# One decoder layer: exp scores and row selections move into a shared pool of six PSUM banks; scaling moves to ScalarE

### What does this kernel compute?

```python
q, k, v = x @ Wq.T, x @ Wk.T, x @ Wv.T          # q: 4 groups x 8 heads x 8; k, v: 8 heads x 8
probs = softmax(einsum('bsqhd,bthd->bqhst', qh, kh) / sqrt(8))
a_dot = einsum('bqhst,bthd->bsqhd', probs, vh)
a_mem = elu(q) @ memory / (elu(q) @ memory_norm)  # per query group
x = layernorm(x + a_dot * (1 - w) + a_mem * w)    # w = sigmoid(memory_weight)
energy = (ctx @ xWq.T + bq) @ (ctx @ xWk.T + bk).T
x = layernorm(x + softmax(energy) applied to x)   # einsum('bln,bmn->blm')
y = relu(x @ w_up + b_up + x @ up_a @ up_b)       # w_up, w_down: 4-bit integers times scales
x = layernorm(x + y @ w_down + b_down + y @ dn_a @ dn_b)
```

### What was edited?

1. `exp_pair` is gone. The shared pool grows from four banks to six, and each half of an exp sub-step, and each half of an `rq`, draws its own bank from it by `claim`, released by the exponential (or the copy) of that half.
2. Normalising `ln1` and `ln2` moves from VectorE to ScalarE, as `x * rstd + shift`; GpSimd also computes `shift = -mean * rstd` (two more small operations). Scaling `energy` by the reciprocal of its sum moves from VectorE to ScalarE as a stage `xattn` of its own.
3. The scratch has term and depth exchanged, and a part is written to all its terms by one DMA whose source is repeated: per batch 5 DMAs for q and 3 for k. SP's stages `qw` and `kw` are split by part, and `fetchk` is a stage apart from `fetch`.
4. In `down` the products of `y_hi` with high and low weights become one matmul of 512 columns over `dn_both`, into the two halves of the bank; VectorE adds the second half in one more instruction.
5. Five small loads move from ScalarE's queue to SP's; the filler transposes at the start are 14 instead of 10.
6. All five order lists and `BANK_ORDER` are new.

```diff
-    EXP_PAIRS, MAX_PAIRS, SHARED_BANKS = 1, 1, 4
+    MAX_PAIRS, SHARED_BANKS = 1, 6
-    q_scratch = nc.dram_tensor("q_scratch", [B, G * HP * HH, TERMS, DH, S], bf16, kind="Internal").ap()
+    q_scratch = nc.dram_tensor("q_scratch", [B, G * HP * HH, DH, TERMS, S], bf16, kind="Internal").ap()
...
+            "exp": lambda n: (sems["probs_ready"], HH * (n[0] * SUB + n[1]) + n[2] + 1),
+            "rq": lambda n: (sems["rq_high"], 1) if n == (0, 1) else (sems["rq_low"], max(2 * n[0] + n[1], 1)),
...
+            elif key[0] == "exp":
+                in_turn += [("exp", (*key[1], hh)) for hh in range(HH)]
...
                 if stage == "qw":
+                    b, part = n
+                    sp.wait_ge((sems["q_high"], sems["q_mid"], sems["q_low"])[part], b + 1)
+                    to = q_scratch[b].rearrange("(c h) d n t -> c (h d) n t", c=CC)
+                    copies = len(range(TERMS)[Q_TERMS[part]])
...
+                            sp.dma_start(to[c, :, Q_TERMS[part]],
+                                         q_parts[:, part, c, :].unsqueeze(1).broadcast_to([P, copies, S]))\
...
             def inverse_root(i, b):
                 step(pool.tensor_scalar(rstd[:, i, b], moments[:, i, b, :, 1:2], EPS, 1.0, ALU.add, ALU.mult))
+                pool.tensor_scalar(shift[:, i, b], moments[:, i, b, :, 0:1], -1.0, None, ALU.mult)\
+                    .then_inc(shift_ready[i], 1)
                 pool.tensor_tensor(rstd[:, i, b], rstd[:, i, b], half[:, :, :], ALU.pow).then_inc(rstd_ready[i], 1)
+                pool.tensor_tensor(shift[:, i, b], shift[:, i, b], rstd[:, i, b], ALU.mult).then_inc(shift_ready[i], 1)
...
+            def normalise(to, src, done, i, b):            # on ScalarE; VectorE's is removed
+                act.wait_ge(rstd_ready[i], b + 1)
+                act.wait_ge(shift_ready[i], 2 * (b + 1))
+                for t in range(ST):
+                    act.activation(to[:, t], src[:, t], ACT.Identity, scale=rstd[:, i, b, t], bias=shift[:, i, b, t])\
+                        .then_inc(done, 1)
...
+                if stage == "xattn":
+                    act.wait_ge(sems["energy_rec"], n + 1)
+                    for t in range(ST):
+                        act.activation(energy[:, t], energy[:, t], ACT.Copy, scale=energy_stat[:, n, 2, t:t + 1])\
...
-                    for t in range(ST):
-                        dve.tensor_scalar(energy[:, t], energy[:, t], energy_stat[:, n, 2, t:t + 1], None, ALU.mult)\
...
                     for hh in range(HH):
-                        if k >= EXP_PAIRS:
-                            pe.wait_ge(sems["probs_ready"], HH * (k - EXP_PAIRS) + hh + 1)
+                        ps, _ = claim("exp", (u, i, hh))
...
-                        for m, (yy, w) in enumerate(((y_hi, dn_hi), (y_hi, dn_lo), (y_lo, dn_hi))):
-                            last = pe.matmul(ps[:, 0:D], yy[:, f, t * P:(t + 1) * P], w[:, f, :],
-                                             start=(f, m) == (0, 0), stop=(f, m) == (FC - 1, 2))
+                        if f > 0:
+                            pe.matmul(ps[:, 0:D], y_lo[:, f, t * P:(t + 1) * P], dn_both[:, f, 0], start=False, stop=False)
+                        last = pe.matmul(ps[:, :], y_hi[:, f, t * P:(t + 1) * P],
+                                         dn_both[:, f].rearrange("p k d -> p (k d)"), start=f == 0, stop=f == FC - 1)
...
-                    dve.tensor_tensor(pre3[:, t], ps[:, 0:D], x2b[:, t], ALU.add).then_inc(sems["down_added"], 1)
+                    step(dve.tensor_tensor(pre3[:, t], ps[:, 0:D], x2b[:, t], ALU.add))
+                    dve.tensor_tensor(pre3[:, t], ps[:, D:2 * D], pre3[:, t], ALU.add).then_inc(sems["down_added"], 1)
```

More of the change, by code:

```diff
@@ L30 @@
 """
-PE_ORDER = """
[L33 to L47, removed]
@@ L53 @@
-<cross:3 cross:3 <down:2.0 down:2.0 <down:2.1 x2T:3 down:2.1 <up:3.0 up:3.0 <up:3.1 up:3.1 <up:3.2 up:3.2 <up:3.3
-up:3.3 <down:3.0 <down:3.1 down:3.0 down:3.1
+BANK_ORDER = """
[3 rows of a table added]
+"""
+BANK_ORDER = """
[5 rows of a table added]
+"""
+BANK_ORDER = """
[5 rows of a table added]
+"""
+PE_ORDER = """
+wkvT:0 xT:0 kv:0 wqT:0 <q:0 q:0 xwT:0 ctxT:0 ctxT:1 rk:0 rq:0 rq:1 rq:2 max:0.0 xq:0 xT:1 max:0.1 mem:0.0 kv:1
+max:0.2 xk:0 mem:0.1 max:0.3 <q:1 rq:3 max:1.0 vt:0 q:1 xT:2 max:1.1 energy:0 loraT:0 max:1.2 maxT:0 loraT:1 loraT:2
+energy:1 max:1.3 kv:2 xq:1 max:2.0 xT:3 exp:0.0 max:2.1 vt:1 maxT:1 up_l:0 exp:0.1 max:2.2 exp:0.2 exp:0.3 max:2.3
@@ L76 @@
-max:6.2 dn_l:2 max:6.3 q:3 max:7.0 spread:0 max:7.1 spread:1 max:7.2 kv:3 max:7.3 sigma:3 dn_w:1 max:8.0 up_w:2
-max:8.1 ln1_stats:0 max:8.2 dn_l:3 ln1:0 max:8.3 dn_w:2 max:9.0 mem:3.0 max:9.1 cross:0 max:9.2 ln2_stats:0 max:9.3
-mem:3.1 max:10.0 ln2:0 max:10.1 up_w:3 max:10.2 dn_w:3 max:10.3 x2T:0 max:11.0 xattnT:3 max:11.1 spread:2 max:11.2
-spread:3 max:11.3 max:12.0 ln1_stats:1 max:12.1 max:12.2 ln1:1 max:12.3 max:13.0 max:13.1 max:13.2 max:13.3 down:0.0
-max:14.0 cross:1 ln2_stats:1 max:14.1 down:0.1 ln3_stats:0 ln2:1 max:14.2 max:14.3 x2T:1 spread:4 max:15.0 spread:5
@@ L81 @@
-max:15.1 max:15.2 ln1_stats:2 max:15.3 ln1:2 cross:2 ln2_stats:2 ln2:2 x2T:2 spread:6 spread:7 ln1_stats:3 down:1.0
-down:1.1 ln1:3 ln3_stats:1 cross:3 ln2_stats:3 ln2:3 x2T:3 down:2.0 down:2.1 ln3_stats:2 up:3.0 up:3.1 up:3.2 up:3.3
-down:3.0 down:3.1 ln3:3
+mix:0 kv:0 q:0 rk:0 mem_rhs:0 rq:0 sigma:0 max:0.0 max:0.1 mem:0.0 max:0.2 max:0.3 kv:1 max:1.0 mem:0.1 max:1.1 q:1
+max:1.2 energy:0 max:1.3 sigma:1 max:2.0 energy:1 max:2.1 xattnT:0 max:2.2 up_l:0 max:2.3 kv:2 max:3.0 up_l:1
+mem:1.0 max:3.1 mem:1.1 xattnT:1 max:3.2 dn_l:0 max:3.3 up_l:2 max:4.0 up_l:3 max:4.1 q:2 max:4.2 sigma:2 max:4.3
@@ new lines @@
+up_w:0 max:5.0 mem:2.0 max:5.1 mem:2.1 max:5.2 up_w:1 max:5.3 energy:2 dn_l:1 max:6.0 xattnT:2 spread:0 max:6.1 q:3
+max:6.2 sigma:3 energy:3 max:6.3 kv:3 max:7.0 spread:1 max:7.1 dn_w:0 max:7.2 ln1_stats:0 max:7.3 mem:3.0 dn_l:2
+max:8.0 up_w:2 max:8.1 up_w:3 max:8.2 mem:3.1 max:8.3 cross:0 xattnT:3 max:9.0 ln2_stats:0 max:9.1 dn_l:3 max:9.2
+dn_w:1 max:9.3 dn_w:2 max:10.0 max:10.1 x2T:0 max:10.2 dn_w:3 spread:2 max:10.3 spread:3 max:11.0 max:11.1
+ln1_stats:1 max:11.2 max:11.3 max:12.0 max:12.1 max:12.2 max:12.3 down:0.0 max:13.0 cross:1 max:13.1 max:13.2
@@ L93 @@
+mem:3.0 max:7.3 max:8.3 ln2_stats:0 max:9.3 max:10.3 ln1_stats:1 up:0.0 up:0.1 up:0.2 max:11.3 up:0.3 ln2:0 max:12.3
+mem:3.1 max:13.3 ln2_stats:1 max:14.3 ln1_stats:2 ln3_stats:0 up:1.0 ln3:0 up:1.1 max:15.3 up:1.2 up:1.3 ln2:1
+ln2_stats:2 ln1_stats:3 ln2:2 up:2.0 up:2.1 ln3_stats:1 up:2.2 up:2.3 ln2_stats:3 ln3:1 ln3_stats:2 ln3:2 ln3:3
+ln2:3 ln3_stats:3
 """
 SP_ORDER = """
[L96 to L97 removed]
@@ L605, in _ @@
                         .then_inc(sems["xT_ready"], 1)
[L606 removed]
+                if stage == "mix":
                     act.wait_ge(sems["ld_weight"], 16)
@@ L729, in _ @@
                         .then_inc(sems["avT_ready"], 1)
+                if stage == "ln1":
+                    if n == 0:
+                        act.wait_ge(sems["sigma_ready"], B)
+                    if n >= 1:
+                        act.wait_ge(sems["cross_added"], n)
+                    normalise(x1, pre, sems["x1_ready"], 0, n)
+                if stage == "ln2":
+                    if n == 0:
+                        act.wait_ge(sems["q_low"], B)
+                    if n >= 1:
+                        act.wait_ge(sems["x2b_ready"], n)
+                        in_bank(act, "x2T", n - 1)
+                    normalise(x2, pre, sems["x2_ready"], 1, n)
                 if stage == "x1T":
```

224 lines of the change are left out of this document (114 added, 110 removed), and 22 rows, old and new, of the table BANK_ORDER.

### Where does the old version spend its time?

The page is one execution under the profiler, slowest core; times in us unless marked ns, Lnnn a source line. Parts: engine busy times, 40 slices in busy tenths (PEclk is TensorE's granted clock), DMA queues, the critical chain, the costliest instruction groups (busy, mean ns, idle before and its releaser), DMA issues.

```text
span 212.1 us, 4193 instructions
## 1 busy us (share of the span) xinstructions
PE 193.0 (91%) x1432; PEld 118.4 (56%) x1432; DVE 160.4 (76%) x274; ACT 136.2 (64%) x299; POOL 89.3 (42%) x153
## 2 busy tenths in 40 slices
PE   4899997499889999999989997999999999999990
PEld 4675653255235455335326834764456658998990
DVE  6229899979999999999999788577962227735763
ACT  0537757637687888778686986667789873641510
POOL 8003968843560140141300466016318440876813
PEclk9999999759999999999999999999999999999998
DMA  6786723437131109242700000000100000001001
GB/s 186 154 173 187 160 69 99 115 89 128 25 90 40 32 14 180 53 104 57 168 5 2 1 3 0 2 4 2 49 5 3 0 3 2 0 5 49 25 25 49
DMA packets 24392, 12.51 MB, mean 59 GB/s; under 512 B 6644, under 2 KB 24244, under 8 KB 24372
## 3 DMA queue, kind: packets, MB, share of 16 engines
q1 hardware_dynamic: 23748, 12.09, 23.9%
q10 hardware_dynamic: 624, 0.17, 0.3%
HBM read 8.08 MB, written 4.00 MB: 57 GB/s over the span
## 4 chain that ended last, share of the span: by engine, by line
PE 50%; DVE 30%; issue 10%; POOL 3%; ACT 3%; ACTq 2%; POOLq 0%; DVEq 0%
DVE maxes L1212 15%; PE shared L1049 9%; PE shared L1063 8%; PE shared L1004 8%; PE exp_pair L987 5%; PE shared L774 5%; PE max_pair L964 4%; DVE arena_b L1105 3%; PE shared L825 2%; PE shared L888 2%; PE shared L1033 2%; PE shared L869 1%; DVE early L1186 1%; PE exp_pair L856 1%; PE shared L816 1%
## 5 line engine op out<-in xcount | busy, mean ns | idle before, releaser
L1212 DVE TENSOR_REDUCE maxes<-max_pair 128x4 f32<-128x1024 f32 x64 | 77.9, 1217 | 11.7 <-PE max_pair L964 11.5
L720 ACT ACTIVATE probs<-exp_pair 128x512 f32<-128x512 f32 x128 | 69.6, 601 | 22.9 <-PE exp_pair L987 22.2
L1004 PE MATMUL shared<-probs,V 128*32 128x512 f32 x256 | 32.8, 602 | 0.0
L964 PE MATMUL max_pair<-KT,QT 48*128 48x256 bf16 x256 | 25.6, 277 | 7.3 <-DVE maxes L1212 7.1
L987 PE MATMUL exp_pair<-QT,KT 50*128 50x512 bf16 x128 | 28.5, 389 | 0.6 <-ACT probs L720 0.3
L537 POOL CAST max_parts<-maxes 128x16 bf16<-128x16 f32 x16 | 3.6, 226 | 45.8 <-DVE maxes L1212 45.6
L964 PEld LDWEIGHTS max_pair<-KT,QT 48*128 48x128 bf16 x256 | 9.0, 95 | 23.1 <-DVE maxes L1212 16.5
L987 PEld LDWEIGHTS exp_pair<-QT,KT 50*128 50x128 bf16 x128 | 7.4, 93 | 24.1 <-ACT probs L720 15.8
L577 POOL TENSOR_TENSOR y_lo<-arena_b,y_hi 128x512 fp32r<-128x512 f32 x12 | 15.7, 1314 | 11.6 <-ACT y_hi L759 11.6
L1049 PE MATMUL shared<-x_hi,up_hi 128*128 128x256 f32 x64 | 19.3, 301 | 0.1
L1063 PE MATMUL shared<-dn_hi,y_hi 128*128 128x256 f32 x64 | 19.1, 299 | 0.0
(11 more groups left out here) (150 smaller groups left out, 378.8 us busy)
## 6 DMA issues: line engine op xcount, KB each, us to landing
q_scratch<-arena_b SPq DMA_DIRECT2D x36, 64.0 KB, 2.1
...
xs<-in_x SPq DMA_DIRECT2D x4, 256.0 KB, 3.2
early<-in_L_ffn_w_down_q SPq DMA_DIRECT2D x4, 256.0 KB, 5.9
early<-in_L_ffn_w_up_q SPq DMA_DIRECT2D x4, 256.0 KB, 6.4
...
```

Source lines behind the costliest of these rows:

```text
L720: act.activation(probs[:, (h % RING) * QP * HH + g * HH + hh], exp_pair[k % EXP_PAIRS][:, hh * 512:(hh + 1) * 512], ACT.Exp, scale=SCALE)\
L964: last = pe.matmul(max_pair[k % MAX_PAIRS][:, (hh * QQ + q) * S:(hh * QQ + q + 1) * S], QT[rows, b, hp, QQ * g + q, t * P:(t + 1) * P], KT ...
L1004: last = pe.matmul(ps[j * VC:(j + 1) * VC, :], V[:, b, t, head], probs[:, (h % RING) * QP * HH + g * HH + hh], start=i == 0, stop=i == HH ...
L1212: dve.tensor_reduce(maxes[:, u % 2, :, QQ * g:QQ * (g + 1), t], max_pair[k % MAX_PAIRS][:, :].rearrange("p (h q t) -> p h q t", h=HH, q=QQ ...
```

### How long did it take before?

| | us |
|---|---|
| time, three runs | 213.57, 214.23, 214.78 (median 214.23) |
| the profiled execution | 214.26 |
| its span, first to last instruction | 212.1 |
| TensorE busy | 193.0 (91%) |
| VectorE busy | 160.4 (76%) |
| ScalarE busy | 136.2 (64%) |
| GpSimd busy | 89.3 (42%) |
| mean granted TensorE clock | 0.981 |

### What happened to the run time?

Run time went down by 3.9%.

The changed kernel takes 205.5 us (median of four runs, 204.24 to 206.18) beside 213.9 for the kernel before on the same chip; the ratio is 0.9605, 95% interval 0.953 to 0.968. The forecast was 206.6. The profiled execution took 206.09 with a span of 204.3.

What follows compares the result with a forecast made beforehand. VectorE was taken to bound up to 118.9 us, TensorE from there to 207.2. Terms -6.1 +1.5 -0.8 -1.0 -1.0 -0.5 +0.2 sum to -7.7: span 204.4, time 206.6 us; own range 204 to 209, outer range 200.5 to 212.0.

Steps and rivals of the forecast that it cites:

- VectorE's work before the border: Before 118.9 us (called max 12.0), eight energy scalings and four normalising instructions leave VectorE: -6.1 us.
- what was carried in: Before the border, ln1_stats:1 and two short aggregates are added to VectorE's work: +1.0 us.
- Reductions back to back: Before the border, VectorE more often idles 0.52 us while TensorE refills the one max pair: +1.5 us, bounds 0 and +3.
- TensorE takes over in the VectorE stage: Rival: before the border TensorE has little idle time, so 3.9 us of the gain is lost: 210.5 us, chance 0.15.
- Exp banks: In TensorE's last stage, a six-bank pool shortens waits of 26 exp pairs: -1.0 us, a third of 2.9.
- Down projection: Two of three 256-column matmuls merge into one, saving one overhead at each of 64 merges: -1.0 us; the skill's formula gives -1.5.
- Start: Before max 0.0, more rq groups cost +0.6, or extra filler transposes bring TensorE's later pace forward, -1.6; taken as -0.5 us.
- TensorE's stage: From 118.9 to 207.2 us TensorE bounds, so twelve normalising instructions leaving VectorE there count nothing.
- moved work: Up 0.3 and av 4.0 leave TensorE's last stage and transposes xattnT:3 enter it: -1.8 us.
- ScalarE held in order: Rival: normalises on ScalarE wait for VectorE and GpSimd with other work queued behind: +12, 218.6 us, chance 0.09.
- Marks: Signs named beforehand for profile and trace: right if timings, busy shares and waits match, wrong if bank waits, ScalarE idling or low clock appear.
- Five row writes: On SP's queue, five q writes per batch take about 3.2 us of issue time instead of 7.63 for twelve; worth 0.

Runs made afterwards that it cites:

- the control: The changed kernel run again with nothing altered, beside the kernel before in the same job: 205.08 us, ratio 0.9572 (0.953 to 0.962).

### Why was the prediction right, and where it was not?

**VectorE's work before the border: right about the work, not about the time.** Forecast -6.1 and +1.0 for what was carried in, 5.1 less; from max 0.0 to max 11.3 VectorE is busy 90.1 us where it was 95.7, 5.6 less. The time between them fell by 1.6 us with as much half clock, by 3.0 without any, where -3.6 was forecast; the -3.7 behind max 1.0 is in part half clock that moved into the first unit. In the new order the work costs its duration if it is put back (4.7 us cost 5.3, 1.6 of it at a lower clock). In the old order, taken away, 5.1 us gave 1.6.

**Reductions back to back: right in kind.** From max 1.0 to 11.3 VectorE's idle time went from 2.8 to 4.9 us, +2.1 for the forecast +1.5, inside its bounds of 0 and 3.

**"TensorE takes over in the VectorE stage": no by its mark, yes from max 4.0 on.** Its mark, over 8 us of waits for max banks, was not reached (6.6). But it said that after 50 us about 1.0 of the relief would be left, since TensorE was idle 3.4 us there. From max 4.0 on none is left: TensorE is 98% busy, and the carried work, which the forecast took as fitting into its gaps, did not fit for nothing. In as much time as before that stretch now holds 2.7 us more of TensorE's work and 1.0 of carried statistics; the 2.7 show as gain behind max 11.3. That the rival's total, 210.5, was too slow is due to TensorE's stage.

**Exp banks: right.** Forecast -1.0; the pool alone gives 0.9, and the pairs' busy time fell to 0.34 where 0.35 was named.

**Down projection: right end of the range, half the size.** The wide one starts the next 0.23 us later, as named (0.22 to 0.24), but two narrow ones take barely more, and the term is -0.54, with +0.55 in the tail. The formula for a matmul by itself in the Trainium skill, page "TensorE: Matmul & The Clock Gate", section "Back-to-back issue gap", gave an estimated 0.216 and -1.5. The trace disagrees with it: 0.23, and a third of the gain.

**Start: a step that failed.** The prediction let four more filler transposes bring the later pace forward, and took the middle of +0.6 and -1.6. In the profiled run kv:0 takes 2.05 us as before, and to max 0.0 the term is +0.6, its upper end; the control has +1.0. Of ten profiled executions with fourteen transposes seven are like this, with the first max between 19.5 and 20.3 us; in three kv:0 takes 1.10 and the first max comes at 16.7 to 17.0. The four with ten transposes are all of the late kind. The term was a draw between courses of the start, and its range too narrow. The prediction also read the granted clock of 1.00 in the first row as the 2.4 GHz level; the last section shows that it isn't.

**TensorE's stage: the step that failed the other way.** "The other twelve run later, where TensorE bounds, and count nothing" was wrong: with them back on VectorE that stage is 1.3 us longer. Adding up, for each line, the time from the start of one TensorE instruction to the start of the next, the 7.3 us are: moved work, 8 fewer av matmuls, 12 fewer up matmuls and one exp pair, 2.7 (forecast 1.8, because four transposes were counted in that lie behind max 11.3 in both lists, and the exp pair was left out); exps 1.2 (1.0); the merge 0.5 (1.0); and some 2.9 that no term held. They can only be waits of TensorE; 1.4 of them show as idle time (2.1 before, 0.65 after), the rest as longer distances between starts. One of them is in the trace before, VectorE in order of time:

```profile
125.72 1.22 DVE L1212 TENSOR_REDUCE maxes<-max_pair 128x4 f32<-128x1024 f32 x1 [0.96 <-PE max_pair L964]
126.86 2.44 DVE L1105 SCALAR_TENSOR_TENSOR arena_b<-arena_b,moments,rstd 128x256 f32<-128x256 f32 x2
129.22 1.21 DVE L1212 TENSOR_REDUCE maxes<-max_pair 128x4 f32<-128x1024 f32 x1
```

A normalise of 2.44 us stands before max 12.3, and TensorE waits 1.48 us for that reduction before it can start max 13.0 at 130.49. TensorE at 98% busy still stood behind VectorE there. How the 1.6 us beyond the 1.3 divide among the new order, the pool and ScalarE is not settled: no run has the new order without the rest.

**ScalarE held in order: not in the changed kernel, but real.** It came, at 7 us, as soon as the same work stood in the old order without a lead; the prediction put it at 12 and gave it 0.09. In the changed kernel ScalarE does wait 8.1 us for GpSimd in two places, behind the last exps. Its two normalising instructions take about 1.1 us (1.09 at 183.75, 1.13 at 165.32) where 0.84 was taken from evictions.

**Marks.** Met: first max within 1 us of 19.3 (19.84), exp pairs, the wide matmul's spacing, TensorE above 97% in its stage (99%). Missed: VectorE above 95% before it (92%), the reductions' wait up by 1.5 (5.1; 3.4 in the control), and the border near 113 us, which came at 117.80. The 113 was not what the terms gave: it counts the -1.8 that belongs behind the border, and without it they give 114.8. The clock was low in two places, a sign named for being wrong, for as long in all as before. Five row writes cost SP 3.5 us of issue where 3.2 was said; that this is worth nothing was not tried.

The sum was right by luck. Against the forecast the start is 1.1 us too long and the time from max 0.0 to max 11.3 is 2.0 too long, and with 0.3 behind TensorE's end both nearly cancel against the 3.5 that TensorE's stage is too short.
